# Four fused layers on one core: low halves and output on VectorE, and a repeated constant product on TensorE, in the last two batches

## What was changed

For batches 30 and 31, VectorE makes the low halves of x3, a1, a2 and a3 and the normalized output, at places of its own list; GpSimd's steps for them return at once. For these batches a3's halves lie in the tiles of the value-output weights (VOh, VOl), no longer in those of a2, and ScalarE makes each high half of a3 right behind its gelu. TensorE gets a step `warm`: `count` matmuls of a constant block of QKh into the bank Y, which nothing reads; it stands at nine places of its list and acts from the given batch on. On GpSimd a1_low, a2_low, a3_low, centre and scale return as x3_low does, and TensorE's last layer multiplies last_high(d) and last_low(d) in the place of a3h and a3l.

```diff
+        def last_high(d):
+            return VOh[:, 0:KB * T] if alone(d) else a3h
+        def last_low(d):
+            return VOl[:, 0:KB * T] if alone(d) else a3l
...
             def x3_low(c):
+                if alone(c):
+                    return
...
             def v_piece(a, n):
+                if n == 0:
+                    pe.wait_ge(xl_sb.sem, xl_sb.value(a))
...
+            def warm(b, first, count):
+                if isinstance(b, int) and b >= first:
+                    pe.wait_ge(yl_sb.sem, yl_sb.value(NB - 1, HP))
+                    pe.wait_ge(negm_sb.sem, negm_sb.value(NB - 1, H))
+                    for _ in range(count):
+                        mm(Y[:, 0:T], QKh[:, 0:P], QKh[:, 0:T], start=True, stop=True)
```

TensorE's list, in order:

```diff
+                at(d, warm, NB - 2, 6)
                 at(d, hidden2, 0, 0, low)
...
+                at(d, warm, NB - 3, 10)
                 at(d, last_layer, 0, low)
...
+                at(d, warm, NB - 2, 10)
                 at(a, weigh, 2, 0)
...
                 at(c, x3_turned)
+                at(c, warm, NB - 1, 8)
                 at(b, shared_down)
...
+                at(b, warm, NB - 1, 8)
                 at(b, x2_turned)
                 at(a, weigh, 4, 0)
                 at(c, ffn_gate_up, 1, low)
                 at(a, y, 7)
+                at(b, warm, NB - 1, 5)
                 at(b, keys_values, 0)
...
                 at(b, linear_queries)
+                at(b, warm, NB - 1, 8)
...
                 at(b, key_value_sums)
+                at(b, warm, NB - 1, 5)
...
                 at(c, ffn_gate_up, 3, low)
+                at(c, warm, NB - 1, 6)
```

ScalarE and VectorE (a1_low_alone, a2_low_alone and a3_low_alone are made like x3_low_alone):

```diff
             def a3_high(d, n):
                 t = slice(512 * n, 512 * n + 512)
-                wait(act, h2_ps, d, 2)
-                wait(act, a3_sb, d, n + 1)
-                act_do(a3h[:, t], a3[:, t], ACT.Copy).then_inc(a3h_sb.sem, 1)
+                if not alone(d):
+                    wait(act, h2_ps, d, 2)
+                    act.wait_ge(a3_sb.sem, a3_sb.value(d, n + 1))
+                    act_do(a3h[:, t], a3[:, t], ACT.Copy).then_inc(a3h_sb.sem, 1)
+            def a3_high_alone(d, n):
+                t = slice(512 * n, 512 * n + 512)
+                if alone(d):
+                    act.wait_ge(a3_sb.sem, a3_sb.value(d, n + 1))
+                    act_do(last_high(d)[:, t], a3[:, t], ACT.Copy).then_inc(a3h_sb.sem, 1)
...
                 at(d, gelu2, 0)
+                at(d, a3_high_alone, 0)
...
                 at(d, gelu2, 1)
+                at(d, a3_high_alone, 1)
...
+            def low_alone(b, out, full, hi, done):
+                v.tensor_tensor(out, full, hi.bitcast(F32), ALU.subtract).then_inc(done.sem, 1)
+            def x3_low_alone(c):
+                if alone(c):
+                    dve.wait_ge(x3h_sb.sem, x3h_sb.value(c))
+                    low_alone(c, x3l[:], x3T[:], x3h[:], x3l_sb)
...
+            def output_alone(d):
+                if alone(d):
+                    dve.wait_ge(out_st.sem, out_st.value(d, 0))
+                    normalize(d, 3, res_ffn, yout, yout_sb)
```

VectorE's list, in order:

```diff
                 at(b, coefficients)
+                at(d, a2_low_alone, 0)
+                at(d, a2_low_alone, 1)
+                at(d, a3_low_alone, 0)
+                at(d, a3_low_alone, 1)
                 at(d, ffn_sum)
...
                 at(d, spread, 3)
+                at(d, output_alone)
                 at(c, x3_ready)
...
                 at(b, x2_ready)
+                at(c, x3_low_alone)
                 at(c, gated, 0)
...
                 at(c, glu, 1)
+                at(c, a1_low_alone, 0)
...
                 at(c, glu, 2)
+                at(c, a1_low_alone, 1)
...
                 at(c, glu, 3)
+                at(c, a1_low_alone, 2)
+                at(c, a1_low_alone, 3)
```

More of the change, by code:

```diff
@@ L845, in last_layer @@
                     w, t = slice(kb * D, (kb + 1) * D), slice(kb * T, (kb + 1) * T)
-                    mm(F[:, 0:T], wh[:, w], a3h[:, t], start=(kb == 0), stop=False)
+                    mm(F[:, 0:T], wh[:, w], last_high(d)[:, t], start=(kb == 0), stop=False)
                     if low:
-                        mm(F[:, 0:T], wl[:, w], a3h[:, t], start=False, stop=False)
-                    ins = mm(F[:, 0:T], wh[:, w], a3l[:, t], start=False, stop=(kb == KB - 1))
+                        mm(F[:, 0:T], wl[:, w], last_high(d)[:, t], start=False, stop=False)
+                    ins = mm(F[:, 0:T], wh[:, w], last_low(d)[:, t], start=False, stop=(kb == KB - 1))
                 if half == 1:
@@ L1513, in x3_ready, with a1_low_alone, a2_low_alone, a3_low_alone @@
                 normalize(c, 2, res, x3, x3_sb)
+            def low_alone(b, out, full, hi, done):
+                v.tensor_tensor(out, full, hi.bitcast(F32), ALU.subtract).then_inc(done.sem, 1)
+            def x3_low_alone(c):
+                if alone(c):
+                    dve.wait_ge(x3h_sb.sem, x3h_sb.value(c))
+                    low_alone(c, x3l[:], x3T[:], x3h[:], x3l_sb)
+            def a1_low_alone(c, j):
+                if alone(c):
+                    t = slice(j * T, (j + 1) * T)
+                    dve.wait_ge(a1h_sb.sem, a1h_sb.value(c, j + 1))
+                    low_alone(c, a1l[:, t], a1[:, t], a1h[:, t], a1l_sb)
+            def a2_low_alone(d, n):
+                if alone(d):
+                    t = slice(n * 512, (n + 1) * 512)
+                    dve.wait_ge(a2h_sb.sem, a2h_sb.value(d, n + 1))
+                    low_alone(d, a2l[:, t], a2[:, t], a2h[:, t], a2l_sb)
+            def a3_low_alone(d, n):
+                if alone(d):
+                    t = slice(n * 512, (n + 1) * 512)
+                    dve.wait_ge(a3h_sb.sem, a3h_sb.value(d, n + 1))
+                    low_alone(d, last_low(d)[:, t], a3[:, t], last_high(d)[:, t], a3l_sb)
+            def output_alone(d):
+                if alone(d):
+                    dve.wait_ge(out_st.sem, out_st.value(d, 0))
+                    normalize(d, 3, res_ffn, yout, yout_sb)
             def gated(c, j):
```

## The program it belongs to

```python
def _L1_ffn_ref(x, w1_w, w1_s, w2_w, w2_s, h1_w, h1_s, h2_w, h2_s, w3_w, w3_s):
    def _tlin(x, w, s):
        return jnp.einsum('bsi,oi->bso', x, w) * s
    h = jax.nn.silu(_tlin(x, w1_w, w1_s)) * _tlin(x, w2_w, w2_s)
    h = jax.nn.gelu(_tlin(h, h1_w, h1_s), approximate=False)
    h = jax.nn.gelu(_tlin(h, h2_w, h2_s), approximate=False)
    return _tlin(h, w3_w, w3_s)
x = L0_attn_x                                        # (32, 256, 128)
x = _layernorm(x + _L0_attn_ref(x, L0_attn_Q, L0_attn_K, L0_attn_VO), axis=-1)
x = _layernorm(x + _L0_ffn_ref(x, ...), axis=-1)     # 64 experts, 8 per token, capacity 64, and a shared one
x = _layernorm(x + _L1_attn_ref(x, L1_attn_Wqkv, L1_attn_Wout, L1_attn_bout), axis=-1)
x = _layernorm(x + _L1_ffn_ref(x, ...), axis=-1)     # hidden width 512
return x
```

## Baseline

| | before |
|---|---|
| time, median of 3 runs | 2210.74 us (2207.14 to 2212.94) |
| the profiled execution's time, its span | 2211.96 us, 2210.2 us |
| mean granted TensorE clock over the span | 0.982 |
| busy share of the span: TensorE, VectorE, ScalarE, GpSimd | 96%, 67%, 65%, 32% |
| shares of the chain that ended last | PE 87%, issue 5%, DVE 4%, ACT 2%, POOL 1% |
| GpSimd, low half a2l or a3l, 128x512, x128 | 1287 ns each |
| VectorE, low half yl, 128x512, x256 | 686 ns each |

### Its profile

The page is one execution under the profiler, slowest core; times in us unless marked ns, Lnnn a source line. Parts: engine busy times, 40 slices in busy tenths (PEclk is TensorE's granted clock), DMA queues, the critical chain, the costliest instruction groups (busy, mean ns, idle before and its releaser), DMA issues.

```text
span 2210.2 us, 58290 instructions
## 1 busy us (share of the span) xinstructions
PE 2123.5 (96%) x18891; PEld 1958.4 (89%) x18891; DVE 1476.9 (67%) x4957; ACT 1432.2 (65%) x2982; POOL 714.3 (32%) x989
## 2 busy tenths in 40 slices
PE   7899999999999999999999999999999999999965
PEld 6698998989999999999999999999999999999855
DVE  6576767767666667666666766666666766666641
ACT  5364666666676666666666667666667676667643
POOL 3141433424233323333333333333333333332233
PEclk9999999999999999999999999999999999999976
DMA  3140403214000000000000000000000000000000
GB/s 110 40 134 21 140 24 105 75 56 121 6 6 8 8 8 8 8 8 8 8 8 8 8 8 8 8 8 8 8 8 8 8 8 7 6 8 8 4 4 5
DMA packets 54291, 57.76 MB, mean 26 GB/s; under 512 B 5872, under 2 KB 51664, under 8 KB 54096
## 3 DMA queue, kind: packets, MB, share of 16 engines
q1 hardware_dynamic: 44880, 43.26, 6.7%
q10 hardware_dynamic: 9216, 12.59, 1.9%
HBM read 51.63 MB, written 4.19 MB: 25 GB/s over the span
## 4 chain that ended last, share of the span: by engine, by line
PE 87%; issue 5%; DVE 4%; ACT 2%; POOL 1%; DMA 0%; ACTq 0%; POOLq 0%; SPq 0%; PEld 0%; DVEq 0%; PEldq 0%
PE OO L615 20%; PE S L576 8%; PE S L585 6%; PE F L814 5%; PE F L817 5%; PE M L671 4%; PE Y L560 4%; PE Y L522 3%; PE Y L524 3%; PE Y L523 3%; PE S L522 3%; PE S L523 2%; PE S L524 2%; PE OO L522 2%; PE OO L524 2%
## 5 line engine op out<-in xcount | busy, mean ns | idle before, releaser
L615 PE MATMUL OO<-V,Ex 128*128 128x129 f32 x4096 | 525.5, 278 | 8.1 <-issue 5.8
L615 PEld LDWEIGHTS OO<-V,Ex 128*128 128x128 f32 x4096 | 488.5, 193 | 12.2 <-issue 8.6
L1011 ACT ACTIVATE Ex<-S 128x512 f32<-128x512 f32 x512 | 297.5, 594 | 202.8 <-PE S L585 199.6
L1324 DVE SCALAR_TENSOR_TENSOR acc<-OO,rden,acc 128x128 f32<-128x128 f32 x960 | 281.7, 344 | 9.4 <-DVE rden L1313 0.3
L1307 DVE TENSOR_REDUCE negm<-Y 128x2 bf16<-128x512 f32 x256 | 176.7, 690 | 162.6 <-PE G L560 157.0
L411 POOL TENSOR_TENSOR a2l<-FF,a2h 128x512 fp32r<-128x512 f32 x128 | 163.3, 1287 | 323.4 <-ACT a2h L1168 267.5
L1301 DVE TENSOR_TENSOR yl<-Y,yh 128x512 fp32r<-128x512 f32 x256 | 175.5, 686 | 119.3 <-ACT yh L998 119.0
L998 ACT ACTIVATE yh<-Y 128x512 fp32r<-128x512 f32 x256 | 153.1, 598 | 74.4 <-PE Y L524 49.7
L411 POOL TENSOR_TENSOR a1l<-wgu_in,a1h 128x384 fp32r<-128x384 f32 x128 | 129.3, 1011 | 183.1 <-ACT a1h L1023 183.1
L585 PE MATMUL S<-ident_bf,negm 128*128 128x128 bf16 x2048 | 184.8, 221 | 0.0
L1307 DVE TENSOR_REDUCE negm<-G 128x2 bf16<-128x512 f32 x256 | 174.5, 681 | 0.1
(11 more groups left out here) (269 smaller groups left out, 6008.6 us busy)
## 6 DMA issues: line engine op xcount, KB each, us to landing
wgu_in<-in_wgu SPq DMA_DIRECT2D x128, 192.0 KB, 2.3
wd_in<-in_wd ACTq DMA_DIRECT2D x64, 192.0 KB, 2.5
xT_in<-in_xT SPq DMA_DIRECT2D x32, 128.0 KB, 2.0
x_res<-in_x SPq DMA_DIRECT2D x32, 128.0 KB, 2.1
out<-yout SPq DMA_DIRECT2D x32, 128.0 KB, 1.8
stage_in<-in_h SPq DMA_DIRECT2D x8, 256.0 KB, 3.1
FF<-in_qk SPq DMA_DIRECT2D x4, 256.0 KB, 4.8
stage_in<-in_vo SPq DMA_DIRECT2D x4, 256.0 KB, 6.4
```

Of the source, the lines that this page charges most:

```text
L615: ins = mm(O[j][:, tc * T:tc * T + D + 1], Ex[:, p % 2, j, c:c + P], V[:, uc, h, :], start=(uc == 0), stop=(uc == TC - 1))
L1011: act_do(Ex[:, p % 2, j, :], S[j][:], ACT.Exp, scale=SCALE).then_inc(ex_sb.sem, 1)
L1324: v.scalar_tensor_tensor(out=acc[:, tc, :], in0=O[j][:, tc * T:tc * T + D], scalar=rden[:, j, tc:tc + 1], in1=(x_res if h == 0 else acc)[: ...
```

## On the chip

The edit cost 5.2% of the run time.

The kernel after takes 2329.82 us (median of 4 runs, 2322.03 to 2363.6), the kernel before 2211.84 us: 1.0517 times as long, 95% interval 1.0497 to 1.0538; this ratio leaves out the slow run of 2363.6 us, which is over 1.5% above the fastest. The prediction was 2203.5 us, faster.

A forecast was written before the change was run, and what follows sets the result against it. Bound: in the last three passes, a bare chain of one or two batches, engines waiting on each other. 5.5 + 3.9 - 3.2, plus 0 to 2 of clock, gains 6 to 8 us: 2203.5 us, 8 in 10 between 2198 and 2208.5.

The forecast's parts named there:

- that the change acts only in the last three passes: Whole kernel: the change acts only in roughly the last 80 us, where the chain of one or two batches is bare.
- The sum for the last three passes: Last three passes: 5.5 + 3.9 - 3.2, plus 0 to 2 us of clock in between, 6 to 8 us gained.
- the last batch: Last batch's chain: faster subtractions, output on VectorE and a higher TensorE clock together give about 5.5 us.
- Its first layer to the last gelu: Last batch, first layer: some 23 of 32 matmuls save 0.09 us each if repeats hold the clock, 2.1 us.
- the wait for the a2 low half: Last batch: VectorE makes a2's low half in about 0.69 us, GpSimd took 1.28 us; minus 0.6 us.
- from the last gelu's start to the last layer's second half: Last batch, a3 low halves: GpSimd's 2.51 us for two; on VectorE the first is done before the second, minus 1.8.
- the output: End of the last batch: making the output on VectorE saves another 0.6 us.
- The batch before it: Batch before the last: the same two subtraction gains, 2.4 us, and about 1.5 us of clock; 3.9 in the sum.
- The costs listed: Added delays: about 3 us from one x3 low half, 1 us from the other, 0.6 us twice from ten repeats.
- The late x3 low half: VectorE reaches it only behind x2; gate product, repeats and x2's transpose follow about 3 us later, returned if clock rises.
- Ten repeats ahead of a transpose: On TensorE: ten repeats ahead of a transpose outlast a 0.5 us wait, costing 0.6 us twice.
- the x3 low half that waits behind the output: On VectorE: the other x3 low half now waits behind the output, costing 1 us.

## Afterwards

### Why the prediction was wrong

The kernel was forecast at 2203.5 us, 7 us faster than before, from what happens in the last three passes; it took 2329.82 us. The main cause of the measured outcome is instruction fetching in TensorE's main loop, where the change adds nothing but one wait. TensorE's list holds two copies of the pipeline, of which one, for inexact FFN weights, is never entered here; the repeats were written into both, and those in the copy that never runs pushed the running loop 226 instructions down its list. With them left out of that copy alone, everything executed being the same, the kernel took 2200.87 us, 0.9955 times the kernel before, and its instruction queue carried 39 packets in the place of 138. With nothing but 113 never-executed matmuls added, the kernel before took 2255.75 us in the place of 2210.82; with 128 added, one whole block of 256 instructions, 2211.39 (one run each).

- **The step that failed: that the change acts only in the last three passes.** It was read from what executes, and the main loop was put at nothing. In the trace of the kernel after, 119 us were lost between batch 4 and batch 31 (1537.0 to 1656.3 us), in 11 reloads of nine 16 KB packets: 119 / 11 = 10.8 us each. One reload is a stop of about 3.6 us where the loop jumps back, one of about 3.5 us behind the jump over the experts' code, and matmuls at the lower clock after each: 3.80 us for a group that takes 1.95 us.
- **Why the place matters** is partly argued. Shown: the loop is 1582 or 1583 instructions long, 6.2 times the 256 by which a shift brought the old time back. With the loop's start at 14018, 14027 and 14274 (194, 203 and 194 past a multiple of 256), its 26 passes behind the first brought one packet at most; with it at 14243 to 14245 (163 to 165) it was fetched again in every profiled run. The first packet of the reload that stopped TensorE at 1301.75 us went out at 1300.8 us, while the pass's last matmuls were running, and eight followed from 1302.0 us on. This would fit a loop that lies in seven blocks at the one place and in eight at the other, and a fetch of the block behind its end that takes the room of its first block. But counted from the start of the list the loop ends within its seventh block at either place (194 + 1582 = 1776 and 164 + 1583 = 1747, of 1792). So the account needs blocks that begin elsewhere, and where they begin on the chip was not measured. The Trainium skill, Runtime: NRT & Kernel Launch, Instruction fetch mechanics, says that TensorE's instruction memory is 128 KiB, a FIFO refilled in 16 KiB blocks of 256 instructions, and that a taken branch to a page outside the current window of two pages waits for a fetch of that page. By its sizes eight blocks fit (an estimate, 128 / 16); the packets' size (0.62 MB / 38) and the stops at the two jumps agree. The window of two pages does not: a loop over six blocks long jumped back 26 times with no packet at all, so for this engine the measurement decides.
- **What stays open** is how often it reloads. In profiled runs with the loop at that place it was 11 times in the kernel after and 4 in the kernel before; with the wait taken out of the one and put into the other, 8 and 1. Runs of that last program lay between 2212.45 and 2303.32 us. The added wait is not needed, as the kernel after without it still took 2246.75 to 2294.93 us; but these five runs are all shorter than the four with it (2322.03 to 2363.6 us). Whether the wait, the start one instruction further on or something else between the runs makes that difference is not shown.
- **The sum for the last three passes was right in size, in part by luck.** For the tail, from the last batch's top-8 step to the end, 6 to 8 us were forecast and 7.2 measured (89.2 to 82.0 us); with the loop back at its place it was 8.9, above that range. In the last batch, from the first hidden layer's start to the end, 5.5 us were forecast and 5.9 measured (24.7 to 18.8 us). Its first layer to the last gelu went from 6.36 to 4.08 us (forecast 2.1 less, by the clock); the wait for the a2 low half gave 0.6 as forecast; from the last gelu's start to the last layer's second half 3.98 became 2.29 us (forecast 1.8 less); the output gave 0.5 (3.5 to 3.0 us from the last inverse deviation to the end; forecast 0.6). The batch before it gave 3.2 us (18.2 to 14.9 us from the copy of the attention output's transpose to the scaling of the FFN's result) where 3.9 were forecast. The costs listed (3, 1 and twice 0.6 us) add up to 5.2; the sum took 3.2 without saying what came back, and the steps below came to 1.8. So a smaller gain and smaller costs offset each other in part.
- **The late x3 low half**, made by VectorE only behind x2, was forecast to push the transpose of x2 back by 3 us: x2's high half moved from 22.3 to 25.4 us after the top-8 step, 3.0 later. The clock gave most of it back, as the copy of the attention output's transpose came only 1.1 us later (34.23 and 35.37); without the repeats it came at 37.09, 2.9 later.
- **Ten repeats ahead of a transpose, 0.6 us twice, was misread.** They stand behind it in the list: from the scaling of the FFN's result to its transposes it took 0.52 us before and 0.53 after. The cost forecast for the x3 low half that waits behind the output, 1 us, was 0.7 (5.53 to 6.20 us from that scaling to the gate product).
- **The split between the two halves of the change:** with VectorE's part alone, no repeats and the loop near its old place, the kernel took 2206.24 us and the tail 86.8 us. The repeats added 6.5 us of gain in the tail by holding the clock: 0.67 without and 0.93 with them in the 10 us where batch 31's first hidden layer runs.

### What to carry to other kernels

Code that never runs still moves the code that does: ahead of a change that adds instructions to an engine with a long loop, ask where that loop will lie, and look in the page's DMA section for the engine's instruction packets; a loop that was held showed none here while it turned. A loss that is spread over passes which the change hardly touches, with idle time that ends on "issue" at the loop's first step, was such a reload here. Moving the loop with instructions that are never executed is a cheap test of it, in both directions, but it takes several runs: at the place that reloads, runs of one program lay up to 91 us apart.

### What was not expected of the hardware

TensorE's loop of 1582 instructions was fetched once and then ran through 26 passes with no instruction packet between 568.7 and 2062.1 us; moved by 226 instructions it was fetched again, nine packets at a time, in some passes and not in others. A stop of 3.6 us was followed by a stretch at a granted clock of 0.50 in the place of 1.00, so a reload cost 10.8 us in the kernel after, more than the sum of its two stops (3.63 + 3.53 us).
